# Moving the source norms and the spline basis of a graph kernel into the rows that its scatter stage writes

### What does this kernel compute?

```python
h = jnp.maximum(_layernorm(x, axis=-1), 0.0)
x = x + _L2_gnn_ref(h, edge_index, edge_attr_3, ...)   # two spline convolutions

def spline_basis(edge_attr):        # 3 coordinates per edge, K = 3
    pos = edge_attr * (K - 1); lo = jnp.floor(pos); frac = pos - lo
    basis = jnp.prod(bits * frac[:, None, :] + (1 - bits) * (1 - frac[:, None, :]), axis=-1)
    idx = jnp.clip(lo[:, None, :] + bits, 0, K - 1); wi = jnp.sum(idx * strides, axis=-1)
def spline_conv(x, edge_index, basis, wi, weight, root, bias):
    xW = jnp.einsum('ni,kio->nko', x, weight)           # 27 weights of 32 x 32
    for s in range(8): msg = msg + basis[:, s, None] * xW[src, wi[:, s]]
    out = jax.ops.segment_sum(msg, dst, num_segments=n) / jnp.clip(deg, 1.0)[:, None]
    return out + x @ root + bias
```

### Which lines change?

A row of a_tab grows from 76 to 117 words (g.ROW): target's and source's plain rows as before, then 32 words of the source's normed row, the 12 words (index and ridden words, of which the three coordinates are replaced by the weights W2), and 9 words, the products of the other two dimensions' weights without inv.

In l1s, after `fill`, DVE runs over 25 pairs of chunks. It makes the basis for four chunks at every second pair, centres a pair of source rows, takes 4 steps of the sort, finishes the pair before (reciprocal, the 9 products of each chunk, ReLU and scale into the row), takes 5 more steps and forms the variance. ACT squares, roots and builds rows in between. SP's store of a chunk also waits for `normed`.

In c1 only the target half is normed. ACT copies the normed source row to S, the 12 words to rows_b and the index to QB, between its square and its root. DVE starts a chunk with W01 = products x inv and the widening, which reads the gathered row itself. The pieces and the two plans are gone; each iteration sums the chunk before. c2 reads the W2 weights in rows_b. Buffers are shared to make room (`six`, slot in QA, where in count).

The core of the diff:

```diff
+    g.ROW = 3 * D + g.CB + 9
-    g.PIECES = [1, 2, 4, 7, 7, 7, 7, 7, 4, 2, 1]
 # layer1_rest, phase l1s, sync
                 sp.wait_ge(built, 3 * (k + 1))
+                sp.wait_ge(normed, k + 1)
 # scalar
+            for j in range(pairs):
+                n = len(pair_of(g, j)) * CH
+                act.wait_ge(centred, j + 1)
+                if j:
+                    act.wait_ge(act_in, j)
+                act.activation(sq[:, 0:n, :], xc[j % 2][:, 0:n, :], ACT.Square).then_inc(squared, 1)
+                if j:
+                    act.wait_ge(based, (j - 1) // 2 + 1)
+                    for k in pair_of(g, j - 1):
+                        put_together(k)
+                act.wait_ge(act_in, j + 1)
+                act.activation(sd[j % 2][:, 0:n], var[:, 0:n], ACT.Sqrt, bias=g.eps[:, :], scale=1.0 / D).then_inc(act_out, 1)
 # vector
+            def scale(j):
...
+                link(v.reciprocal(rs[:, 0:n], sd[j % 2][:, 0:n]))
+                for i, k in enumerate(pair_of(g, j)):
+                    r, at = rows[k % NT], i * CH
+                    if k >= NT:
+                        v.wait_ge(rstored[k % NT], 16 * (k // NT))
+                    basis.products(v, link, r[:, :, 3 * D + g.CB:g.ROW], k)
+                    v.scalar_tensor_tensor(r[:, :, 2 * D:3 * D], xc[j % 2][:, at:at + CH, :], 0.0,
+                                           over(rs[:, at:at + CH], 2, D), ALU.max, ALU.mult).then_inc(normed, 1)
+            for j in range(pairs):
+                if j % 2 == 0:
+                    basis.vector(v, link, j // 2)
+                    v.sem_inc(based, 1)
+                centre(j)
+                sort(4)
+                if j:
+                    v.wait_ge(lk, link.n)
+                    scale(j - 1)
+                sort(5)
+                variance(j)
 # conv1_edges, gpsimd
                     pool.wait_ge(read, c - NR + 1)
+                    pool.wait_ge(copied, 3 * (c - NR + 1))
 # scalar
+                    act.copy(S[:, cols, :], r[:, :, K:K + D]).then_inc(copied, 1)
+                    act.copy(rows_b[:, cols, 0:g.CB], r[:, :, K + D:K + D + g.CB]).then_inc(copied, 1)
+                    act.copy(QB[:, cols], r[:, :, K + D]).then_inc(copied, 1)
 # vector
+            def widen(c):
+                cols, r = slice(c * CH, (c + 1) * CH), ring[c % NR]
+                v.wait_ge(got[c % NR], 16 * CH * (c // NR + 1))
+                link.inc(v.tensor_tensor(W01[:, cols, :], r[:, :, K + D + g.CB:g.ROW], over(inv[:, cols, 0], 2, 9), ALU.mult))
+                sp_.widen(v, c, r[:, :, K:K + D], r[:, :, K + D + 1:K + D + 4])
             def centre(c):
-                link.inc(v.tensor_copy(rows_b[:, cols, 0:g.CB], r[:, :, K:K + g.CB]))
-                link.inc(v.tensor_scalar(QB[:, cols], r[:, :, K], 1.0, None, ALU.mult))
-                link(v.tensor_reduce(s, h, AX.X, ALU.add))
+                link(v.tensor_reduce(t.s[:, :], h, AX.X, ALU.add))
             def scale(c):
-                link(v.scalar_tensor_tensor(S[:, c * CH:(c + 1) * CH, :], xc[:, :, 0, :], 0.0, over(rs[:, :, 0], 2, D),
-                                            ALU.max, ALU.mult))
             for c in range(g.NCH + 1):
                 if c < g.NCH:
+                    widen(c)
                     centre(c)
+                if c:
+                    v.wait_ge(ran, 2 * c)
+                    sp_.weigh_first(v, link, c - 1)
                 if c < g.NCH:
                     variance(c)
...
-                for k in todo:
-                    if k > todo[0]:
-                        sp_.weigh_first(v, link, k)
-                        sp_.weigh_second(v, k)
...
-                    sp_.weigh_last(v, link, k)
+                if c:
+                    sp_.weigh_last(v, link, c - 1)
```

More of the change, by code:

```diff
@@ L1371, in vector, with layer1_rest @@
         v.sem_inc(self.known, 1)
-def layer1_rest(g, A, B, Z, ZT, PB, stats, inv, rows_b):
+def layer1_rest(g, A, B, Z, ZT, QA, PB, stats, inv, rows_b):
     W, N = g.W, g.N
@@ L1438, in layer1_rest @@
         NR, NT = 3, 3
+        pairs = -(-g.NCH // 2)
         lk, made, sent = ph.sem("lk"), ph.sem("made"), [ph.sem(f"sent{i}") for i in range(NR)]
         xgot = [ph.sem(f"xgot{i}") for i in range(NR)]
-        x1, xs = ([ph.sb(f"{n}{i}", [P, CH, D]) for i in range(NR)] for n in ("x1", "xs"))
+        six = ph.sb("six", [P, 2 * NR * CH, D])
+        x1, xs = ([six[:, (o + i) * CH:(o + i + 1) * CH, :] for i in range(NR)] for o in (0, NR))
+        xc, sq = [six[:, i * 2 * CH:(i + 1) * 2 * CH, :] for i in range(2)], six[:, 4 * CH:6 * CH, :]
+        s, var, rs = (ph.sb(f"ln_{n}", [P, 2 * CH]) for n in ("s", "var", "rs"))
+        sd = ph.sb2("ln_sd", [P, 2 * CH])
+        centred, squared, act_in, act_out = (ph.sem("ln_" + n) for n in ("centred", "squared", "in", "out"))
+        based, normed = ph.sem("based"), ph.sem("normed")
+        basis = Basis(ph, g, rows_b, 4 * CH)
         linked = ph.sb("linked", [P, W])
@@ L1495, in _, with put_together @@
         def _(act):
-            act.wait_ge(spread, 1)
-            for k in range(g.NCH):
+            def put_together(k):
                 cols, r = slice(k * CH, (k + 1) * CH), rows[k % NT]
@@ L1599, in _, with lin_cols @@
             fill()
+            v.wait_ge(made, g.NCH)
+            for j in range(pairs):
[9 more added lines that the diff above has]
+                variance(j)
+            v.wait_ge(lk, link.n)
+            scale(pairs - 1)
+            v.wait_ge(normed, g.NCH)
             sort(None)
+def lin_cols(t, g, j):
+    return t[:, 2 * j * CH:min(2 * j + 2, g.NCH) * CH, :]
 class Segments:
@@ L1762, in flatten, with conv1_edges @@
             act.copy(self.hzT[c % 2][0:3 * D, u * 512:(u + 1) * 512], self.psT[n % self.nT][0:3 * D, :]).then_inc(self.flat, 1)
-def conv1_edges(g, B, rows_b, inv, W2, W01, S, QB, table):
-    N2, NR = 2 * CH, 4
+def conv1_edges(g, B, rows_b, inv, W01, S, QB, table):
+    NR = 4
     K = 2 * D
[L1770 to L1779, removed]
     with Phase(g, "c1") as ph:
@@ L1783, in conv1_edges @@
         owned, centred, squared = ph.sem("owned"), ph.sem("centred"), ph.sem("squared")
-        read, nready, skept, ran = ph.sem("read"), ph.sem("nready"), ph.sem2("skept"), ph.sem("ran")
-        t = norm_tiles(ph, N2)
-        ring, delta = [ph.sb(f"ring{i}", [P, CH, K + g.CB]) for i in range(NR)], [ph.sb(f"delta{i}", [P, CH, D]) for i in range(NR)]
+        read, copied, nready, skept, ran = ph.sem("read"), ph.sem("copied"), ph.sem("nready"), ph.sem2("skept"), ph.sem("ran")
+        t = norm_tiles(ph, CH)
+        ring, delta = [ph.sb(f"ring{i}", [P, CH, g.ROW]) for i in range(NR)], [ph.sb(f"delta{i}", [P, CH, D]) for i in range(NR)]
         hd = ph.sb2("hd", [P, CH, D])
         seg = Segments(ph, g, B, table)
[L1789 to L1793, removed]
+        sp_ = Spline(ph, g, W01, seg, 2)
         block = ph.block()
@@ L1811, in _ @@
                 load(c)
[L1812 to L1819, removed]
+            for c in range(g.NCH):
+                sp.wait_ge(owned, c + 1)
+                sp.dma_start(lin(g, g.x2_lin, c), ring[c % NR][:, :, 0:K]).then_inc(kept[c % NR], 16)
+                if c + NR < g.NCH:
+                    load(c + NR)
                 if c:
[L1821 to L1824, removed]
+                    seg.keep(sp, c - 1)
+                sp.wait_ge(nready, c + 1)
+                sp.dma_start(lin(g, g.dst_lin, c), hd[c % 2][:, :, :]).then_inc(skept[c % 2], 16)
+            seg.keep(sp, g.NCH - 1)
             for i in range(NR):
@@ L1980, in load_ahead, with conv2_edges @@
             load(c + n)
-def conv2_edges(g, B, W2, W01, S, QB, table, onto):
+def conv2_edges(g, B, rows_b, W01, S, QB, table, onto):
     N2, NR = 2 * CH, 3
@@ L2877, in build @@
             layer01_edges(g, a, A, H, QA, ZT, stats)
[L2878 removed]
+            layer1_rest(g, A, B, H, ZT, QA, PB, stats, inv, rows_b)
         QB = sb("QB", [P, g.W], I32)
```

124 lines of the change are left out of this document (62 added, 62 removed).

### What does the profiler show before the change?

The page is one execution under the profiler, slowest core; times in us unless marked ns, Lnnn a source line. Parts: engine busy times, 40 slices in busy tenths (PEclk is TensorE's granted clock), DMA queues, the critical chain, the costliest instruction groups (busy, mean ns, idle before and its releaser), DMA issues. The chain is left out here.

```text
span 6367.5 us, 39408 instructions
## 1 busy us (share of the span) xinstructions
PE 2226.5 (35%) x7897; PEld 1458.1 (23%) x7897; DVE 4459.6 (70%) x8449; ACT 1486.5 (23%) x2709; POOL 4497.6 (71%) x4334
## 2 busy tenths in 40 slices
PE   0000000000522330001565577743337776776221
PEld 0000000000411110001343356633324443333110
DVE  9999996798488589804888778867756665765110
ACT  0000000220311120100222133335545554553000
POOL 7777777778677708777755177757767776775777
PEclk9999999999755565555666678865569988997555
DMA  1111111111377503402323133446645554564110
GB/s 44 28 29 37 28 28 31 22 23 21 88 121 122 87 21 86 133 10 49 84 68 72 36 60 64 65 72 104 100 79 84 86 87 72 91 85 83 47 49 21
DMA packets 646166, 400.49 MB, mean 63 GB/s; under 512 B 357903, under 2 KB 603572, under 8 KB 645671
## 3 DMA queue, kind: packets, MB, share of 16 engines
q0 software_dynamic: 138304, 79.39, 16.9%
q1 hardware_dynamic: 488060, 290.84, 15.7%
q10 hardware_dynamic: 19562, 27.75, 1.3%
HBM read 221.09 MB, written 179.22 MB: 63 GB/s over the span
## 5 line engine op out<-in xcount | busy, mean ns | idle before, releaser
L974 POOL DMA_INDIRECT gin_ring<-tab,QB x784 | 794.6, 1014 | 249.5 <-issue 238.5
L974 POOL DMA_INDIRECT c_ring<-tab,QB x784 | 768.7, 980 | 259.5 <-issue 238.4
L1752 PE MATMUL c_psU<-spline,c_hzT 97*128 97x288 f32 x1568 | 597.4, 535 | 93.9 <-DVE c_V L1707 88.7
L1514 POOL DMA_INDIRECT nodes<-H,a_out x392 | 432.9, 1104 | 184.2 <-issue 118.2
L974 POOL DMA_INDIRECT c_ring<-a_tab,b_place x392 | 390.7, 997 | 205.3 <-issue 114.4
L974 POOL DMA_INDIRECT sort_ring<-in_x_dram,sort_raw x392 | 435.1, 1110 | 119.9 <-issue 119.2
L974 POOL DMA_INDIRECT l_ring<-in_x_dram,a_own x376 | 429.4, 1142 | 123.2 <-issue 114.3
L974 POOL DMA_INDIRECT sort_ring<-xe_tab,b_place x392 | 422.3, 1077 | 122.6 <-issue 119.2
L974 POOL DMA_INDIRECT l_ring<-agg_tab,QA x392 | 406.2, 1036 | 119.3 <-issue 119.3
L2696 POOL DMA_INDIRECT out_dram<-out_rowr,b_out x392 | 386.5, 986 | 142.9 <-issue 119.1
L1752 PEld LDWEIGHTS c_psU<-spline,c_hzT 97*128 97x128 f32 x1568 | 374.0, 254 | 247.7 <-ACT c_hzT L1762 80.9
(11 more groups left out here) (642 smaller groups left out, 7501.0 us busy)
## 6 DMA issues: line engine op xcount, KB each, us to landing
tab<-c_rows SPq DMA_DIRECT2D x147, 128.0 KB, 2.5
a_tab<-l1s_rows SPq DMA_DIRECT2D x49, 304.0 KB
x_lin<-c_ring SPq DMA_DIRECT2D x49, 256.0 KB, 2.8
c_din<-dst_lin SPq DMA_DIRECT2D x98, 128.0 KB, 2.7
c_ring<-tab SPq DMA_DIRECT2D x98, 128.0 KB, 2.6
c_ring<-tab,QB POOLq DMA_INDIRECT x784, 3.6
dst_lin<-c_yd SPq DMA_DIRECT2D x98, 128.0 KB
c_xin<-x_lin SPq DMA_DIRECT2D x98, 128.0 KB
```

Of the source, the lines that this page charges most:

```text
L974: pool.indirect_dma_start(out=ring[:, at + j, :], out_offset=None, in_=table, in_offset=bass.IndirectOffsetOnAxis(ap=idx[:, w:w + 1], axis ...
L1514: pool.indirect_dma_start(out=g.nodes2, out_offset=bass.IndirectOffsetOnAxis(ap=A.out[:, w:w + 1], axis=0), in_=Z[:, w, :], in_offset=None ...
L1752: ins = pe.matmul(self.psU[i % 2][:, t, 0:288], self.hzT[c % 2][:, (2 * i + t) * P:(2 * i + t + 1) * P], w[:, :, :].rearrange("p o j -> p ...
```

### What were the times without the change?

| | us |
|---|---|
| median of three executions | 6368.8 (6367.98 to 6371.58) |
| the profiled execution | 6369.3 |
| its span, first to last instruction | 6367.5 |
| scatter stage, first scatter to c1's first gather | 2374.73 to 2936.17 |
| c1, first gather to c2's first gather | 2936.17 to 3648.16 |
| c2, first gather to the next stage's | 3648.16 to 4195.26 |

### Faster or slower?

Faster: a run takes 2.5% less time than it did.

| | before | after |
|---|---|---|
| median | 6368.4 us (4 runs, 6362.0 to 6371.6) | 6209.4 us (4 runs, 6206.9 to 6212.1) |
| profiled span | 6367.5 | 6209.1 |
| up to the first scatter | 2374.7 | 2377.8 |
| scatter stage, first scatter to c1's first gather | 561.4 | 564.0 |
| c1, first gather to c2's first gather | 712.0 | 551.9 |

The ratio is 0.975, 95% interval 0.9734 to 0.9765. The change takes 159 us off, 7 more than the 152 forecast, and all of it comes from c1 (160). What lies around it moved by 4 us or less, no more than between two executions of one kernel.

A forecast was written before the change was run, and what follows sets the result against it. GpSimd was taken to bound the scatter stage, VectorE the first spline stage, so VectorE work moves under the scatters. 6369.3 - 161 + 9 = 6217.3, given as 6217 us; range 6193 to 6262.

The forecast's parts named there:

- c1's DVE terms: First spline stage: copies, norm halves, S write and small operations leave VectorE's 11.86 us chunk; inv product and hd wait enter.
- T: VectorE's predicted time for one chunk of the first spline stage: 10.6 us, bounds 10.4 and 10.95.
- The PE wait in T: VectorE's wait for TensorE in each c1 chunk: 0.34 us becomes 0.61 at the low clock, nothing at the high one.
- Length of c1: First spline stage, first gather to next stage's first: 550.8 us against 712.0, a gain of 161.
- Which engine binds: First spline stage: VectorE at 10.6 us a chunk sets the pace, just above GpSimd's own need of 10.4.
- Basis without a term: First spline stage: basis pieces (5.60 us for four chunks) leave, but lie outside the plain chunk's 11.86, so need no term.
- ACT's copies and SP's order hidden: First spline stage: ScalarE's three copies, some 0.9 us a chunk, and Sync's earlier store of sums cost nothing.
- Scatter stage, DVE: VectorE's added 167 us there stays hidden; paced by row stores at the end, it finishes at 2861 to 2881, before GpSimd.
- Scatter stage, POOL: GpSimd's scatters slow beside VectorE's added work, the cost not hidden: 9 us, bounds 0 and 25.
- The slow c1 loop: Rival: first spline stage keeps about 11.4 us a chunk through the VectorE, TensorE and ScalarE loop; 38 more, 6255; chance 0.12.
- POOL locked out by every two-input operation: Rival: in the scatter stage added two-input VectorE work blocks GpSimd fully, 91 us in place of 9; 6299; chance 0.05.
- Store trips unhidden: Rival: no row-store round trip in the scatter stage is hidden, VectorE ends 214 us behind GpSimd; 6431; chance 0.03.

The follow-up runs named there:

- experiment 5: Changed kernel plus three unread 512-element VectorE operations per scatter-stage pair, in two kernels: two-input products, scatter stage 576.2 us; one-input sums, 564.1; without, 564.0.

### Why was the prediction right?

- **c1's DVE terms.** The terms gave T = 10.62, and 10.3 without a wait for PE. Without one the measured chunk is 10.15 to 10.31, and over all chunks it is 10.5. The largest terms, norm halves and S write with the 0.10 on hd against them, are 1.23 us net; put back they took 1.17, so they are confirmed. That the stage then grew by 63.9 for 65 is in part luck, as 8 of these us are waits for PE. The 0.17 for the product with inv is 0.12 from start to start.
- **The PE wait in T was mis-sized.** I gave it a clock of 0.67 and 0.61 us at the low level. The clock rose to 0.81 in the middle of c1, and the waits for PE in c1 are 9.5 us in all, 0.2 a chunk. T was 10.5.
- **Length of c1.** 551.9 for 550.8, through two errors that cancel. The 48 iterations took 504.4 us for 508.8; but the first, which I put at 4.5 us because it has no sums, took 10.2, since DVE waited 5.5 us there for the second chunk's rows. That the sum came within 1 us is luck. The rest held: 11.3 us to the first chunk (11.3), 26.1 of tail (26.2). The idle time ahead of the mended rows is 24.34 where I gave 35.
- **Which engine binds.** The prediction had DVE slower than POOL by 0.2 us a chunk. The shortened sums and the copies on DVE show that the two stand together: with DVE relieved a chunk still takes 10.27 us, for 10.5.
- **Basis without a term.** It held: the pieces had been outside the 11.86. Of the 160 us some 64 are the source norm (measured, with the waits for PE that go with it); 12.25 pieces of 5.60 are 69, an estimate from the rows of before that no run tested, since none put the basis back into c1. The rest are copies, waits and the lag of the sums; no run took them apart.
- **ACT's copies and SP's order hidden.** ACT idles 1.81 us ahead of the root. POOL's idle times that name the copy of QB are 6.4 us in pieces of 0.3, no longer than its issue alone.
- **Scatter stage, DVE.** Last work at 2863, in the window of 2861 to 2881. Waits for row stores, from the waits of DVE and of ACT:

```profile
DVE l1s_rows L2844 <- DMA a_tab<-l1s_rows: 5.4, 4, 1.9
```

```profile
ACT l1s_rows L1509 <- DMA a_tab<-l1s_rows: 5.1, 4, 2.1
```

  10.5 us in 8 waits. I had expected stores every 3.6 to 4.9 us that pace the last 8 pairs, and that is what SP's timeline shows: from 2804.26 to 2862.82 it issues a store every 3.66 us, 16 of them, each after the landing of the one before. Two of them, with the load between:

```profile
2829.58 0.53 SPq L1493 DMA_DIRECT2D a_tab<-l1s_rows  x1
2832.71 0.36 SPq L1482 DMA_DIRECT2D l1s_rows<-xd_lin  x1
2833.18 0.52 SPq L1493 DMA_DIRECT2D a_tab<-l1s_rows  x1
```

- **Scatter stage, POOL.** +9 was forecast, with bounds 0 and 25; it is +2.6, and 0.3 to 4.9 over the seven executions. The mean scatter went from 1104 to 1111 ns. This term was put too high. The 120 scatters from the 231st on, beside an idle DVE before and a busy one now, took 4.9 us more where the spacing of 1.333 would give 5.5; and the 70 from the 101st on, beside the start of the sort in both, took 1.9 less, 1.34 us each for 1.37, for which the forecast had no term. 2 of the 9 were a margin. Some 6 of the 8 us between forecast and median lie here.
- **The rivals.** The slow c1 loop (11.4 us a chunk) didn't come: the chunks took 10.5. (The range's upper end, 6262, stands 7 us above this case's 6255 without a term for them.) POOL locked out by every two-input operation: refuted by 2.6 us, and by experiment 5 even for unwaited runs of three (12 of 47 us). Store trips unhidden: 10.5 us of waits. All gain lost: no.

### What carries over to other kernels?

Look for a stage in which another engine sets the end, and count its spare time on the engine that is late elsewhere: 152 us of VectorE's busy time put under a stage of scatters cost 2.6 us there, and the next stage got 160 shorter. Such a move ends where the next engine stands; read that by the lead of the producer over the consumer, since the lists of waits didn't show it. Once two engines keep step, try an edit in the whole stage: shorter gathers bought with two waits of 0.12 us lost 19 us.

### What did the runs show of the hardware?

- 32 unwaited multiply-adds of 392 elements, each with two tensors and a per-partition scalar, held one scatter for 26.4 us; with a wait after each, scatters took 1.7 us. Three unwaited two-input products of 512 made one scatter 1.50 us (1.29 in the mean of 54), three one-input sums left it at 0.98 (1.02 in the mean of 55). Why a run of 32 holds a scatter for nearly its whole length and one of three doesn't wasn't taken apart.
- Between 3100 and 3400 us TensorE's granted clock (levels 0.5 and 1, that is 1.2 and 2.4 GHz) was 0.81 in the changed kernel, 0.83 with short sums, 0.77 with the copies on DVE and 0.74 with the source norm back, with 681, 713, 636 and 610 matmuls in the window and PE busy for 196 to 201 us in each. In these four, the faster the stage fed PE, the more of it ran at the high level. Added DVE work came with longer waits for PE, 11 us beside 25 for the copies and 8 beside 57 for the source norm. That the lower clock made them isn't shown: the norm's kernel has the lower clock and the shorter waits.
